# Graph diffusion and edge attention: ends added by VectorE, GpSimd's work and the node table in another order, 23 unread products in the tail

## What was changed

- `add_ends` moves from GpSimd to VectorE, where it stands after `y_split(c, 0, 1)`.
- GpSimd: `gather_z` takes a list of tiles, and its last tile stands between the two `rsqrt` of x1; the first two splits of x for chunk c+1 are made at the end of body c; in the tail, `gather_z` stands behind the four `rsqrt` of x1.
- ScalarE normalises x1's tiles 1 and 2 one copy earlier, and in the tail normalises all four tiles of chunk 2 after `u_hi`. `lin` waits for the stored u.
- VectorE: the counts for the node table leave `edge_onehots` and come in two parts later in the first chunk; in the tail all `z_stats` stand behind the softmax, with `u_lo` between them.
- TensorE: 23 products into a bank that nothing reads, before the tail's `attention`.

```diff
@@ gpsimd
-            def add_ends(cc):
-                for t in range(ET):
-                    pool.wait_ge(ends_landed[t], 32 * (cc + 1))
-                    pool.tensor_tensor(both_rows(t), both_rows(t), dst_rows(t), ALU.add).then_inc(ends_added, 1)
-
-            def gather_z(cc):
+            def gather_z(cc, tiles):
...
-                for t in range(NT):
+                for t in tiles:
                     pool.indirect_dma_start(r2[:, t, :], None, u_rows_d, bass.IndirectOffsetOnAxis(
                         ap=node_u[:, t:t + 1], axis=0), compute_op=ALU.add).then_inc(z_landed[t], 16)
...
-                pool.wait_ge(x_loaded, 16 * NT * (c + 1))
-                if attend:
-                    split_x(c, 0)
+                if head:
+                    pool.wait_ge(x_loaded, 16 * NT)
+                    split_x(c, 1)
+                else:
                     if c >= 2:
-                        gather_z(c - 2)
+                        gather_z(c - 2, range(NT - 1))
                     rsqrt(0, c - 1, 0, 2)
-                split_x(c, 1)
-                if attend:
+                    if c >= 2:
+                        gather_z(c - 2, range(NT - 1, NT))
                     rsqrt(0, c - 1, 2, 2)
                 split_x(c, 2)
...
-                if attend:
+                else:
                     gather_ends(c - 1)
                     if c >= 2:
                         rsqrt(1, c - 2, 0, 2)
                         rsqrt(1, c - 2, 2, 2)
-                    add_ends(c - 1)
                 split_x(c, 3)
+                if c + 1 < CHUNKS:
+                    pool.wait_ge(x_loaded, 16 * NT * (c + 2))
+                    split_x(c + 1, 0)
+                    split_x(c + 1, 1)
...
             def tail(cc):
-                gather_z(cc - 1)
                 rsqrt(0, cc, 0, 1)
                 rsqrt(0, cc, 1, 1)
                 x1_split(cc, 0)
                 rsqrt(0, cc, 2, 1)
                 rsqrt(0, cc, 3, 1)
+                gather_z(cc - 1, range(NT))
                 rsqrt(1, cc - 1, 0, 2)
                 rsqrt(1, cc - 1, 2, 2)
                 pool.wait_ge(ln_done[1], NT * cc)
@@ scalar
             def lin(cc, p, q_bank, v_bank):
+                if p == 0:
+                    need(act, u_stored, 16 * ET * cc)
...
                     normalise(0, c - 1, 0, x1)
+                    normalise(0, c - 1, 1, x1)
                     baby_hi(c, 0, 1)
-                    normalise(0, c - 1, 1, x1)
+                    normalise(0, c - 1, 2, x1)
                     baby_hi(c, 0, 2)
                     xt_copy(c, 1)
-                    normalise(0, c - 1, 2, x1)
...
                 exponential(cc)
-                for t in range(PAIRS):
-                    normalise(1, cc - 1, t, r2)
                 for p in range(2):
                     av_copy(cc, p)
                 for t in range(ET):
                     u_hi(cc, t)
-                for t in range(PAIRS, NT):
+                for t in range(NT):
                     normalise(1, cc - 1, t, r2)
@@ tensor
+                for i in range(23):
+                    pe.matmul(yps[:, 2, :], ident_r[:, :], y2h[:, i % NT, :], start=True, stop=True)
                 attention(cc, yps[:, 1, :], yps[:, 2, :])
@@ vector
             def edge_onehots():
 
-                for t in range(NT):
-                    for op, total, marks in ((ALU.is_le, upto_f, sme), (ALU.is_equal, has_f, smf)):
-                        ins = dve.tensor_scalar(marks[:, :], rows_f[:, 0:E], iota_c[:, t:t + 1], 0.0, op, ALU.add, accum_out=total[:, t:t + 1])
-                    link(ins)
-                link(dve.tensor_scalar(has_f, has_f, 1.0, None, ALU.min))
...
+            def node_counts(tiles):
+
+                for t in tiles:
+                    for op, total, marks in ((ALU.is_le, upto_f, sme), (ALU.is_equal, has_f, smf)):
+                        ins = dve.tensor_scalar(marks[:, :], rows_f[:, 0:E], iota_c[:, t:t + 1], 0.0, op, ALU.add, accum_out=total[:, t:t + 1])
+                    link(ins)
+
+            def node_rows():
+
+                link(dve.tensor_scalar(has_f, has_f, 1.0, None, ALU.min))
...
+            def add_ends(cc):
+                for t in range(ET):
+                    dve.wait_ge(ends_landed[t], 32 * (cc + 1))
+                    dve.tensor_tensor(both_rows(t), both_rows(t), dst_rows(t), ALU.add).then_inc(ends_added, 1)
@@ vector, body: after y_split(c, 0, 1, attend)
                 if head:
                     edge_onehots()
+                else:
+                    add_ends(c - 1)
@@ vector, body: before y_split(c, 2, 0, attend)
                 if head:
                     u_copy(1)
+                    node_counts(range(PAIRS))
@@ vector, body: before y_split(c, 3, 0, attend), behind log_rep
+                    node_counts(range(PAIRS, NT))
+                    node_rows()
@@ vector, tail
-                for t in range(PAIRS):
-                    z_stats(cc - 1, t)
-                moments(1, cc - 1, 0, 2)
                 for b in range(CB):
                     gather_lo(cc, b, ...)
...
-                for t in range(PAIRS, NT):
-                    z_stats(cc - 1, t)
+                z_stats(cc - 1, 0)
+                z_stats(cc - 1, 1)
+                u_lo(cc, 0)
+                z_stats(cc - 1, 2)
+                moments(1, cc - 1, 0, 2)
+                u_lo(cc, 1)
+                z_stats(cc - 1, 3)
                 moments(1, cc - 1, 2, 2)
-                for t in range(ET):
-                    u_lo(cc, t)
                 dve.wait_ge(ln_shift[1], NT * cc)
```

More of the change, by code:

```diff
@@ L1115, in edge_onehots @@
             def edge_onehots():
-                for t in range(NT):
-                    for op, total, marks in ((ALU.is_le, upto_f, sme), (ALU.is_equal, has_f, smf)):
-                        ins = dve.tensor_scalar(marks[:, :], rows_f[:, 0:E], iota_c[:, t:t + 1], 0.0, op, ALU.add, accum_out=total[:, t:t + 1])
-                    link(ins)
-                link(dve.tensor_scalar(has_f, has_f, 1.0, None, ALU.min))
-                link(dve.tensor_scalar(upto_f, upto_f, -1.0 - E, None, ALU.add))
-                link(dve.tensor_tensor(upto_f, upto_f, has_f, ALU.mult))
-                dve.tensor_scalar(node_u, upto_f, float(E), None, ALU.add).then_inc(nodes_ready, 1)
                 dve.wait_ge(zero_stored, 16)
@@ L1139, in edge_onehots @@
                 link(ins)
+            def node_counts(tiles):
[5 more added lines that the diff above has]
+                link(dve.tensor_scalar(has_f, has_f, 1.0, None, ALU.min))
+                link(dve.tensor_scalar(upto_f, upto_f, -1.0 - E, None, ALU.add))
+                link(dve.tensor_tensor(upto_f, upto_f, has_f, ALU.mult))
+                dve.tensor_scalar(node_u, upto_f, float(E), None, ALU.add).then_inc(nodes_ready, 1)
                 dve.sem_inc(tv_free, 1)
```

## The computation

```python
# layer 0: eight Euler steps
h = x @ fc_in_w.T + fc_in_b
alph = sigmoid(alpha_train)[:, None]
w_eff = w * clip(d, 0, 1) @ w.T
for _ in range(8):
    f = alph * 0.5 * (adj @ h - h) + h @ w_eff - h + x
    h = h + f / 8
x1 = layernorm(x + h)

# layer 1: attention over edges, 4 heads of 32
Xq, Xv = x1 @ W_lin.T, x1 @ W_val.T
e = sum(leaky_relu(Xq[:, src] + Xq[:, dst], 0.2) * a) + log(adj[src, dst] + 1e-8)
attn = softmax of e over the edges that share a src
Y = segment_sum(attn * Xv[:, dst], src)
out = layernorm(x1 + Y @ W_out.T)
```

## Where the time went without the edit

| | before |
|---|---|
| time, median of 3 | 426.84 us |
| the profiled execution, its time / its span | 427.06 / 425.3 us |
| TensorE busy | 387.2 us (91%) |
| VectorE busy | 252.4 us (59%) |
| ScalarE busy | 145.1 us (34%) |
| GpSimd busy | 127.0 us (30%) |
| granted TensorE clock, mean of the run | 0.969 of full |
| granted clock from 400 to 412 us | 0.50 |

### One profiled run, no edit

The page is one execution under the profiler, slowest core; times in us unless marked ns, Lnnn a source line. Parts: engine busy times, 40 slices in busy tenths (PEclk is TensorE's granted clock), DMA queues, the critical chain, the costliest instruction groups (busy, mean ns, idle before and its releaser), DMA issues.

```text
span 425.3 us, 5394 instructions
## 1 busy us (share of the span) xinstructions
PE 387.2 (91%) x1945; PEld 332.5 (78%) x1945; DVE 252.4 (59%) x721; ACT 145.1 (34%) x312; POOL 127.0 (30%) x165
## 2 busy tenths in 40 slices
PE   4999996999999999999998999999979999978390
PEld 3778895999888998988887989878969898755280
DVE  7858658333586234784672348746722487567745
ACT  3512411131215243422244543314354433154442
POOL 6101030010024610043749000457480002582025
PEclk9999999999999999999999999999999999999755
DMA  7200000300002300603424004343330021430113
GB/s 221 33 2 0 2 0 1 100 1 2 0 2 99 99 2 0 198 1 78 97 101 123 0 26 119 106 104 86 107 100 2 25 50 75 103 47 2 49 49 99
DMA packets 26943, 24.54 MB, mean 58 GB/s; under 512 B 2978, under 2 KB 20260, under 8 KB 26916
## 3 DMA queue, kind: packets, MB, share of 16 engines
q1 hardware_dynamic: 23348, 17.90, 13.8%
q0 software_dynamic: 2752, 6.29, 7.1%
q10 hardware_dynamic: 816, 0.00, 0.1%
HBM read 15.28 MB, written 8.91 MB: 57 GB/s over the span
## 4 chain that ended last, share of the span: by engine, by line
PE 61%; DVE 20%; POOL 9%; issue 4%; ACT 3%; DMA 2%; SPq 0%; DVEq 0%; POOLq 0%; ACTq 0%
PE yps L700 19%; PE left L768 14%; PE left L790 12%; PE att L700 7%; POOL rstd L399 3%; DVE tv L1222 3%; PE att L756 2%; DVE smg L1284 2%; POOL r L428 1%; PE att L797 1%; DMA x_rows<-y 1%; DVE y L1257 1%; POOL tv L417 1%; DVE tv L1216 1%; POOL tv L411 1%
## 5 line engine op out<-in xcount | busy, mean ns | idle before, releaser
L700 PE MATMUL yps<-rh,kth 128*128 128x384 f32 x192 | 65.9, 343 | 0.0
L700 PE MATMUL yps<-rl,kth 128*128 128x384 f32 x192 | 64.7, 337 | 0.0
L700 PE MATMUL yps<-rh,ktl 128*128 128x384 f32 x192 | 64.7, 337 | 0.0
L1188 DVE TENSOR_TENSOR y2l<-yps,y2h 128x256 fp32r<-128x256 f32 x32 | 13.5, 422 | 58.5 <-ACT y L551 58.4
L1180 DVE TENSOR_TENSOR ktl<-left,kth 128x512 fp32r<-128x512 f32 x32 | 22.0, 688 | 39.6 <-ACT kth L528 39.5
L469 POOL TENSOR_TENSOR avl<-tv,avh 128x512 fp32r<-128x512 f32 x6 | 8.8, 1473 | 106.9 <-ACT avh L571 106.9
L550 ACT ACTIVATE y2h<-yps 128x256 fp32r<-128x256 f32 x32 | 12.3, 384 | 77.7 <-PE yps L700 77.5
L700 PEld LDWEIGHTS yps<-rh,kth 128*128 128x128 f32 x192 | 36.5, 190 | 0.6 <-issue 0.2
L700 PEld LDWEIGHTS yps<-rl,kth 128*128 128x128 f32 x192 | 36.5, 190 | 0.4
L700 PEld LDWEIGHTS yps<-rh,ktl 128*128 128x128 f32 x192 | 36.4, 190 | 0.0
L528 ACT ACTIVATE kth<-left 128x512 fp32r<-128x512 f32 x32 | 19.1, 596 | 44.5 <-PE left L768 44.2
(11 more groups left out here) (295 smaller groups left out, 948.4 us busy)
## 6 DMA issues: line engine op xcount, KB each, us to landing
xraw<-in_x_dram SPq DMA_DIRECT2D x16, 256.0 KB, 4.1
x_rows<-y SPq DMA_DIRECT2D x12, 256.0 KB, 2.0
r<-x_rows SPq DMA_DIRECT2D x3, 1024.0 KB, 8.0
out_dram<-r SPq DMA_DIRECT2D x12, 256.0 KB, 2.3
u_rows_d<-tv SPq DMA_DIRECT2D x6, 256.0 KB, 2.1
r<-in_adj_dram SPq DMA_DIRECT2D x4, 256.0 KB, 3.5
out_dram<-xraw SPq DMA_DIRECT2D x4, 256.0 KB, 2.3
r<-u_rows_d,small POOLq DMA_INDIRECT x12, 5.5
```

Source lines behind the costliest of these rows:

```text
L700: mm = pe.matmul(out_ap, l, r, start=(i == 0), stop=(i == len(todo) - 1))
L1188: dve.tensor_tensor(y2l[:, rows, cols], ps[:, :, 2 * D:3 * D], y2h[:, rows, cols].bitcast(F32), ALU.subtract)
```

## Timing with the edit

The kernel now needs 1.1% less time.

The changed kernel takes 421.69 us (median of 4 runs, 420.45 to 424.34) against 426.89 us for the kernel before (median of 4 on the same chips, 425.99 to 428.45). The ratio is 0.9887, with a 95% interval of 0.9838 to 0.9936: faster by 1.1%, where 417.7 us had been forecast, and above the range's upper end of 420.5.

A forecast was written before the change was run, and what follows sets the result against it. TensorE was taken to bound the chunks, and VectorE, GpSimd and ScalarE in turn the last normalisations. 426.84 - 3.2 (table) - 4.3 (ends) - 1.6 (clock) = 417.7 us, nothing from the tail; range 415.0 to 420.5.

The forecast's parts named there:

- The direction: Whole kernel: faster by over 0.2% with chance 0.95, within 0.2% 0.02, slower 0.03.
- The waits that were to go: TensorE's waits: 3.2 us for VectorE's split, 4.3 for the ends, 1.6 for x1's first split; products fill another of 5.3.
- The main cause of the gain: Third and fourth chunks: VectorE adds the ends some 4 us earlier, winning 4.3 us of waits and 1.6 of lower clock.
- The feared reverse: VectorE, awaiting gathered ends, delays TensorE's splits in three chunks by 2 to 3 us each; 429 us; slower had chance 0.03.
- The node table: First chunk: counts and follow-ups, about 5 us, run later in VectorE's slack, so TensorE's 3.2 us wait for a split goes.
- that the chunks lose nothing elsewhere: All four chunks: the sum held only gains of 3.2, 4.3 and 1.6 us, with no term for a loss.
- the clock counted as certain: Fourth chunk: 1.6 us of lower clock behind the wait for the ends goes; no clock loss elsewhere stood in the sum.
- The tail: After the chunks: 1.6 us won at x1's first split against a first root 1.8 us later; comes out even.
- x1's first split: Tail: GpSimd's four gathers no longer precede x1's reciprocal roots, so the split is ready when TensorE has done, 1.6 us won.
- the 23 products: Tail: at 0.23 us each they fill TensorE's 5.3 us wait and should keep the clock at 2.4 GHz.
- the last norm's first root: Tail: GpSimd must wait for ScalarE's four normalisations, 6.4 us, so this root begins 1.8 us later against the softmax.
- The output's last product: Tail: with the clock kept at 2.4 GHz, the last products come 4 to 5 us earlier.

## Looking back

### Why the prediction was wrong in its size

The forecast was 417.7 us: 9.1 us won in the chunks, nothing in the tail. The direction was right. 5.2 us came by the medians, 5.7 between the profiled spans. The waits that were to go did go; two losses that the sum did not have, 2.5 us by GpSimd's early splits and 1.5 us by a lower clock, took back the rest.

**The main cause of the gain: right, and of the forecast size.** VectorE instead of GpSimd adds the gathered ends, so TensorE no longer waits for them in the third and fourth chunk, and the clock no longer falls behind the second wait. The forecast was 4.3 + 1.6 = 5.9 us. Alone in the kernel before, this part won 6.4 us by the trace from the end of the second chunk on (1.85 in the third chunk, 4.6 from there to the last norm); in the full change the traces show 1.85 and 4.4, the former after taking out a loss of 0.7 in the same chunk. Alone it took 423.55 us, 3.8 us less by the ratio to the kernel before (2.3 to 5.3); a lower clock near 54 us took back 1.5 us of the 6.4 in its profile. VectorE added the ends in the fourth chunk some 4 us earlier against the work around them, as forecast, and was done 1.5 us ahead of TensorE, where about 1 us had been said. The feared reverse, that VectorE would stand waiting for the ends and hold up TensorE, did not come: it waited 0.96 us there.

**The node table: right.** Forecast 3.2 us. Alone, it moved the start of the same products in the first chunk from 79.61 to 76.07 us, 3.5 us; with it alone the kernel took 423.07 us (ratio 0.9891, 0.9845 to 0.9937).

**The step that failed: that the chunks lose nothing elsewhere.** The sum had no term for GpSimd's splits of the next chunk's x, now made at the end of a chunk. In the second chunk they ran beside three VectorE operations of the softmax with two SBUF operands each, which took 0.82, 1.48 and 0.71 us in place of 0.42, 0.41 and 0.42; TensorE, which waits for them there, lost 1.75 us. The Trainium skill's page "SBUF — State Buffer", section "Who interferes with whom", says that a VectorE instruction with two SBUF inputs contends with a GpSimd instruction that reads SBUF, because its second input comes through the shared read interface. The trace agrees, also in the opposite case: the operation that reads one operand from PSUM kept its 0.41 us beside a 1.35 us GpSimd split. In the third chunk the same splits held GpSimd for the attention's values, 0.7 us. With only these splits put behind the attention's values the kernel took 418.35 us, 3.3 us less than the changed one by the medians. The traces give 2.5 us of this to the splits (1.8 in the second chunk, 0.7 in the third); of the rest, the lower clock near 54 us, absent in that profile, gave 1.2, and a lower clock in the tail took 0.7.

**The second miss: the clock counted as certain.** The forecast took back 1.6 us of lower clock in the fourth chunk (1.8 came) and assumed that it stays up elsewhere. In the profile of the changed kernel it was at 0.50 near 54 us, which cost 1.5 us. The change is not needed for it, nor does it always bring it: up to there TensorE's instructions are the same in all eight kernels profiled, and three of the eight show the fall (the changed kernel, the changed one without the 23 products, the kernel before with only the ends changed) and five do not, two of them with the changed order of the first chunk. Whether that order makes the fall more frequent is not shown, with one profile of each kernel. The Trainium skill's page "TensorE: Matmul & The Clock Gate", section "What's actually happening", says that the hardware judges how busy the array has recently been in a window that runs free of the kernel's start, so that the point at which the clock changes varies. The eight profiles vary by more than the point: near 54 us the clock falls in three and stays up in five; what sets it they don't show.

**The tail: even, as forecast, though some of its terms were off.** The forecast had x1's first split 1.6 us earlier (TensorE's gathers started 1.57 us earlier against the work before them), the 23 products holding 2.4 GHz through the wait (the clock was 1.00 until 396 us), and the last norm's first root 1.8 us later against the softmax, behind ScalarE's four normalisations (1.36 us; they took 6.26 us, and the root waited 3.84 us for them). With only the tail changed the kernel took 426.94 us, a ratio of 0.9984 (0.9956 to 1.0011). Without the 23 products the changed kernel took 423.16 us, 1.5 us more by the medians, though the runs overlap, and 1.7 us more between the profiled spans, as the lower clock holds up VectorE's chain of statistics. The output's last product, forecast 4 to 5 us earlier against the first product behind the softmax, came 3.5 us earlier (14.2 us behind it before, 10.7 after, since the clock did fall later, at 398 us), and this vanishes in the wait for ScalarE. That the tail came out even was in part luck: it was put together from 1.6 us won at the first split and 1.8 lost at the root; at the end of the softmax 1.15 us of the 1.57 were left (28.31 us behind x1's first moments, 29.46 before), 1.36 were lost behind it, and the two misses cancel. With buffers and semaphores of its own for the last norm, the kernel took 418.88 us, and 3.9 us went between the last two norms.

The sum by the traces: -3.5 (table) + 1.5 (clock near 54 us) + 1.75 (splits beside the softmax) - 1.85 (ends, third chunk) + 0.7 (splits ahead of the attention's values) - 4.4 (ends, fourth chunk) + 0.2 (tail) = -5.6 us, against -5.7 between the spans. The other new places of GpSimd's and ScalarE's work in the chunks were not run alone; this sum leaves them 0.1 us.

### What to carry to other kernels

When work moves to another time on GpSimd, look at what VectorE does at that time, and count its operations with two SBUF operands as slower (here by 0.3 to 1.1 us each); the one with an operand in PSUM was not touched. Work that is done early on an engine with an order of its own belongs behind whatever the critical engine will ask of it next. In a tail, keep buffers of consecutive norms apart: here a wait for a buffer, not for a value, held the last norm's first root for 3.84 us and ate all that the faster products had won.

### What the runs showed of the hardware

The granted clock fell to 0.5 near 54 us in three of eight profiles in which TensorE had the same instructions up to there. One such fall costs about 1.5 us. The kernel with buffers of its own for the last norm showed none there, and one near 180 us instead (0.57 from 180 to 184 us), behind a TensorE wait of 2.2 us; behind the same wait, 2.3 us long, the changed kernel stayed at 1.00. Differences below 2 us between two single profiles of this kernel need a look at the clock first; the kernel before itself ranged from 424.17 to 429.73 us in the runs beside these experiments.

23 products of 512 columns (5.37 us of the chain) in place of a wait of 5.3 us kept the clock at 1.00 through it; without them it was 0.50 from 392 to 404 us. Even with them the clock was down from 398 to 400 us in the changed kernel, after a wait of 1.7 us, and was not in the same stretch of the kernel with buffers of its own for the last norm. In the kernel with GpSimd's early splits put later it was down already from 394 to 398 us.
